# x read once for quantising, a ring of two weight blocks, and later evictions in the layer norm stage, in an attention and int8 projection kernel on eight cores

**Trace summary.** The page is one execution under the profiler, slowest core; times in us unless marked ns, Lnnn a source line. Parts: engine busy times, 40 slices in busy tenths (PEclk is TensorE's granted clock), DMA queues, the critical chain, the costliest instruction groups (busy, mean ns, idle before and its releaser), DMA issues.

```text
span 3517.5 us, 72304 instructions; the slowest of 8 cores (3476.4 to 3517.5 us)
## 1 busy us (share of the span) xinstructions
PE 3271.4 (93%) x25728; PEld 1926.7 (55%) x25728; DVE 1769.9 (50%) x3459; ACT 818.8 (23%) x1650; POOL 669.0 (19%) x923
## 2 busy tenths in 40 slices
PE   4999889888999999899999999999979899999999
PEld 4975546464646465655656656565534344444444
DVE  3755545554555555555555555555456344344434
ACT  3642222222222222223233333333222000000000
POOL 2213323332333333330000000001221200000000
PEclk9999999999999999999999999999999999999999
DMA  8579999999999999998777767787997655345533
GB/s 222 182 124 172 159 157 167 175 161 158 167 176 173 183 174 172 168 180 116 108 111 108 107 105 110 112 118 139 185 200 149 188 176 165 131 148 167 165 116 106
DMA packets 876157, 536.48 MB, mean 153 GB/s; under 512 B 675488, under 2 KB 743072, under 8 KB 875808
## 3 DMA queue, kind: packets, MB, share of 16 engines
q1 hardware_dynamic: 792640, 333.12, 49.2%
q0 software_dynamic: 83168, 198.75, 29.1%
HBM read 338.72 MB, written 83.89 MB: 120 GB/s over the span
## 4 chain that ended last, share of the span: by engine, by line
PE 62%; DMA 22%; SPq 9%; DVE 3%; issue 3%; ACT 1%; POOL 1%; DVEq 0%; ACTq 0%; POOLq 0%
PE pj_ps L614 23%; PE pj_ps L609 21%; DMA pt_big<-p_big 11%; PE pj_ps L605 6%; DMA qt<-qb 5%; PE o_ps L658 5%; PE s_ps L637 4%; SPq L338 3%; DMA pt_sm<-p_sm 3%; SPq L341 3%; DVE ngm L837 1%; PE o_ps L574 1%; DMA out<-xst 1%; PE pj_ps L574 1%; SPq L348 1%
## 5 line engine op out<-in xcount | busy, mean ns | idle before, releaser
L609 PE MATMUL pj_ps<-xT,W 128*128 128x512 bf16 x5760 | 1320.1, 383 | 0.0
L609 PEld LDWEIGHTS pj_ps<-xT,W 128*128 128x128 bf16 x5760 | 564.7, 99 | 653.9 <-issue 26.6
L837 DVE TENSOR_REDUCE ngm<-s_ps 128x1 f32<-128x128 f32 (+15 forms) x512 | 661.2, 1291 | 54.5 <-DVE s_ps L835 2.5
L861 DVE SCALAR_TENSOR_TENSOR at_st<-o_ps,rcp,bvt 128x128 f32<-128x128 f32 x512 | 179.2, 350 | 765.0 <-PE o_ps L658 755.8
L744 ACT ACTIVATE p_big<-s_ps,ngm 128x1024 bf16<-128x1024 f32 (+7 forms) x256 | 189.5, 740 | 1195.6 <-DVE ngm L837 748.5
L605 PEld LDWEIGHTS pj_ps<-W,xT 128*128 128x128 bf16 x7680 | 446.2, 99 | 19.7 <-issue 1.6
L605 PE MATMUL pj_ps<-W,xT 128*128 128x128 bf16 x7680 | 456.7, 221 | 0.0
L614 PE MATMUL pj_ps<-xT 128*128 128x512 bf16 x2048 | 455.7, 383 | 0.0
L416 POOL DMA_DIRECT2D W<-wqkv x256 | 140.4, 554 | 1646.0 <-PE pj_ps L609 1124.2
L614 PEld LDWEIGHTS pj_ps<-xT 128*128 128x128 bf16 x2048 | 201.9, 99 | 243.4 <-issue 10.2
L658 PE MATMUL o_ps<-v,pt_big 128*128 128x128 bf16 x3200 | 236.1, 220 | 105.2 <-DMA pt_big<-p_big 103.5
(11 more groups left out here) (71 smaller groups left out, 2139.3 us busy)
## 6 DMA issues: line engine op xcount, KB each, us to landing
W<-wqkv POOLq DMA_DIRECT2D x256, 256.0 KB, 5.1
xp<-x POOLq DMA_DIRECT2D x128, 512.0 KB, 7.0
x_pc<-x SPq DMA_DIRECT2D x64, 512.0 KB, 8.2
s_at<-at_st SPq DMA_DIRECT2D x512, 64.0 KB, 3.4
xT<-wf POOLq DMA_DIRECT2D x128, 256.0 KB, 5.0
xst<-x SPq DMA_DIRECT2D x110, 256.0 KB, 2.7
ast<-s_at SPq DMA_DIRECT2D x110, 256.0 KB, 3.2
out<-xst SPq DMA_DIRECT2D x110, 256.0 KB, 2.0
```

The source lines that it names most:

```text
L609: ins = pe.matmul(ps[:], W[:, w, k, :], xT[:, 4 * tc:4 * tc + 4, k, :], start=(k == 0), stop=(k == NK - 1))
L837: v.reduce_max(ngm[:, n % 4:n % 4 + 1], s_ps[:, base:base + nl], AXX, negate=True).then_inc(mx_done, 1)
L861: v.scalar_tensor_tensor(at_st[n % 3][:], o_ps[n % 2][:, 0:128], rcp[:, n % 4:n % 4 + 1], bvt[g % 2][:], ALU.mult, ALU.add).then_inc(o_don ...
```

**Old kernel.**

- time, median of 3 executions: 3536.23 us (3511.91 to 3616.09)
- the profiled execution: 3519.1 us, span of its slowest core 3517.5 us
- spans of the eight cores: 3476.4 to 3517.5 us, granted clock 0.979 to 0.986
- PE busy: 3271.4 us (93% of the span)
- DVE, ACT, POOL busy: 1769.9, 818.8, 669.0 us
- PE busy in 0 to 100 us and in 100 to 200 us: 53.10 and 97.95 us
- DMA moved: 536.48 MB, mean 153 GB/s
- POOL: xp<-xp,nmean,rstd x128: 1200 ns each
- POOL: xp<-x issues: 128, of 512 KB, the first at 252.2 us, the last at 1561.4 us

**Task.**

```python
def _layernorm(x, axis=-1, eps=1e-5):
    m = jnp.mean(x, axis=axis, keepdims=True)
    v = jnp.var(x, axis=axis, keepdims=True)
    return (x - m) / jnp.sqrt(v + eps)

# x: (8, 2048, 4096) f32, one batch row on each core; 32 heads of 128, 16 heads of k and v
def _L0_attn_ref(x, Wq, bq, Wk, bk, Wv, bv):
    q = (x @ Wq.T + bq).reshape(B, T, N_HEADS, HEAD_DIM)
    k = (x @ Wk.T + bk).reshape(B, T, N_KV_HEADS, HEAD_DIM)
    v = (x @ Wv.T + bv).reshape(B, T, N_KV_HEADS, HEAD_DIM)
    ...
    scores = jnp.einsum('bgkqd,bkld->bgkql', q, k) * SCALE
    scores = jnp.where(causal, scores, jnp.float32(-jnp.inf))
    w = jax.nn.softmax(scores, axis=-1)
    out = jnp.einsum('bgkql,bkld->bgkqd', w, v)
    ...

def _L0_ffn_ref(x, w_int8, weight_scale, matmul_out_scale):
    xf = x.astype(jnp.float32)
    x_scales = jnp.max(jnp.abs(xf), axis=-1, keepdims=True) / 127.0
    x_int8 = jnp.clip(jnp.round(xf / x_scales), -128, 127).astype(jnp.int8)
    x_scales_h = x_scales[..., 0].astype(jnp.float16)
    y = jnp.einsum('mk,nk->mn', x_int8.reshape(-1, K), w_int8, preferred_element_type=jnp.int32)
    y = (y.astype(jnp.float32).reshape(B, S, -1) * matmul_out_scale[0]).astype(jnp.float16)
    return y * weight_scale * x_scales_h[:, :, None]

xn = _layernorm(x, axis=-1)
x = x + _L0_attn_ref(xn, ...) + _L0_ffn_ref(xn, ...)
```

**Patch.** The quantising goes from eight slots for a tile (four pieces read for the maxima, the same four read again for the rounding, each 512 KB) to 24 half slots: the tile is read once, in eight pieces of 256 KB at most one per half slot, normalised in place, held in four buffers, and rounded once the scale is there. The two more buffers take the place of one weight block, so the ring has two blocks, and block b is loaded when block b-2 has been used. GpSimd now goes by half slots, on the semaphore of the scores. The last group's order of blocks is k, q, q, v, with its last two blocks in places that the quantising has left. In the layer norm stage VectorE evicts a tile's projections five tiles of statistics later, not three. In the last stage GpSimd stores and loads strips ahead of the last four tiles' loads.

```diff
--- before.py
+++ after.py
@@ -30,8 +30,11 @@
 N_SLOTS = FFN0 + NB * NT
 N_ITEMS = 512
 LAST_TC = (0, 3, 1, 2)
-Q_STEP0 = 6
-N_STEPS = 8 * NT
+LAST_KINDS = (0, 2, 3, 1)
+Q_PERIOD = 24
+Q_LOAD = (4, 5, 6, 7, 12, 13, 14, 15)
+Q_NORM = (7, 9, 15, 17)
+Q_ROUND = (20, 22, 24, 26)
 F_POOL = 18
 FFN_ORDER = ([(0, t) for t in range(8)] + [(1, t) for t in range(8)]
              + [(1, t) for t in range(8, 16)] + [(0, t) for t in range(8, 16)]
@@ -42,7 +45,7 @@
 
 def slot_of(g, kind, tc):
     if g == NG - 1:
-        return 16 * (g - 1) + 4 * tc + kind
+        return 16 * (g - 1) + 4 * tc + LAST_KINDS.index(kind)
     if kind == 3:
         return 16 * (g - 1) + 12 + LAST_TC.index(tc)
     return 16 * (g - 1) + 4 * kind + tc
...
@@ -63,9 +66,9 @@
     b = 4 * (g - 1) + kind
     if b == 0:
         return 4
-    if g == NG - 1 and kind == 3:
-        return 3
-    return (b - 1) % 3
+    if g == NG - 1 and kind >= 2:
+        return kind
+    return (b - 1) % 2
 
 
 def w_use(g, kind):
@@ -79,6 +82,11 @@
     head, j = r // 16, r % 16
     qt = j // 2 if j % 2 == 0 else 15 - j // 2
     return g, head, qt
+
+
+def q_at(hs, h):
+
+    return [(t, c) for t in range(NT) for c in range(len(hs)) if Q_PERIOD * t + hs[c] == h]
 
 
 def x_slot(i):
@@ -146,12 +154,12 @@
 
     A0 = R0 + 1376
     W = at("W", [128, 5, NK, 128], BF16, A0)
-    A1 = A0 + 3 * 8192
-    xp = [at(f"xp{i}", [128, 1024], F32, A1 + 4096 * i) for i in range(2)]
-    qb = [at(f"qb{i}", [128, 1024], BF16, A1 + 8192 + 2048 * i) for i in range(2)]
-    qt_sb = [at(f"qt{i}", [128, 8, 128], BF16, A1 + 12288 + 2048 * i) for i in range(2)]
-    qX = [at(f"qX{i}", [128, T], BF16, A1 + 8192 + 4096 * i) for i in range(2)]
-    A2 = A1 + 16384
+    A1 = A0 + 2 * 8192
+    xp = [at(f"xp{i}", [128, 1024], F32, A1 + 4096 * i) for i in range(4)]
+    qb = [at(f"qb{i}", [128, 1024], BF16, A1 + 16384 + 2048 * i) for i in range(2)]
+    qt_sb = [at(f"qt{i}", [128, 8, 128], BF16, A1 + 20480 + 2048 * i) for i in range(2)]
+    qX = [at(f"qX{i}", [128, T], BF16, A1 + 16384 + 4096 * i) for i in range(2)]
+    A2 = A1 + 24576
     kT1 = at("kT1", [128, T], BF16, A2)
     v1 = at("v1", [128, NT, 128], BF16, A2 + 4096)
     p_big = at("p_big", [128, 2048], BF16, A2 + 8192)
...
@@ -381,14 +389,10 @@
                 store_at(n)
                 if n % 32 == 31 and n // 32 + 2 < NG:
                     load_bv(n // 32 + 2)
-
-                step = (n + 3) // 2 - 1 - Q_STEP0
-                if 0 <= step < N_STEPS and step % 8 >= 4:
-                    m = 4 * (step // 8) + step % 8 - 4
-                    if n % 2 == 1:
-                        transpose_xq(m)
-                    else:
-                        store_xq(m)
+                for t, c in q_at(Q_ROUND, n):
+                    store_xq(4 * t + c)
+                for t, c in q_at(Q_ROUND, n + 2):
+                    transpose_xq(4 * t + c)
                 if n == 477:
                     load_ws(0)
                 if n == 480:
@@ -423,36 +427,28 @@
                                  x_pc[x_slot(i)][:], nmean[:, tt:tt + 1], rstd[:, tt:tt + 1],
                                  ALU.add, ALU.mult).then_inc(np_done, 1)
 
-            def load_xp(step):
-                t, r = step // 8, step % 8
-                c = r % 4
-                if step >= 2:
-                    u = step - 2
-                    if u % 8 < 4:
-                        gp.wait_ge(p1_done, 4 * (u // 8) + u % 8 + 1)
-                    else:
-                        gp.wait_ge(qb_done, 4 * (u // 8) + u % 8 - 3)
-                gp.dma_start(out=xp[step % 2][:],
-                             in_=x[t * 128:(t + 1) * 128, c * 1024:(c + 1) * 1024]
-                             ).then_inc(xp_ld[step % 2], 16)
-
-            def quant_step(step):
-                t, r = step // 8, step % 8
-                buf = xp[step % 2]
-                gp.wait_ge(xp_ld[step % 2], 16 * (step // 2 + 1))
-                gp.tensor_scalar(buf[:], buf[:], nmean[:, t:t + 1], rstd[:, t:t + 1],
+            def load_xp(t, i):
+                c = i // 2
+                if t >= 1:
+                    gp.wait_ge(qb_done, 4 * (t - 1) + c + 1)
+                gp.dma_start(out=xp[c][:, i % 2 * 512:(i % 2 + 1) * 512],
+                             in_=x[t * 128:(t + 1) * 128, i * 512:(i + 1) * 512]
+                             ).then_inc(xp_ld[c], 16)
+
+            def norm_xp(t, c):
+                gp.wait_ge(xp_ld[c], 32 * (t + 1))
+                gp.tensor_scalar(xp[c][:], xp[c][:], nmean[:, t:t + 1], rstd[:, t:t + 1],
                                  ALU.add, ALU.mult).then_inc(pn_done, 1)
-                if r < 4:
-                    return
-                m = 4 * t + r - 4
-                gp.wait_ge(pn_done, step + 1)
+
+            def round_xp(t, c):
+                m = 4 * t + c
                 gp.wait_ge(inv_done, t + 1)
-                gp.tensor_scalar(buf[:], buf[:], inv_all[:, t:t + 1], MAGIC,
+                gp.tensor_scalar(xp[c][:], xp[c][:], inv_all[:, t:t + 1], MAGIC,
                                  ALU.mult, ALU.add).then_inc(pq_done, 1)
                 gp.wait_ge(pq_done, m + 1)
                 if m >= 2:
                     gp.wait_ge(qt_ld, 16 * (m - 1))
-                gp.tensor_scalar(qb[m % 2][:], buf[:], -MAGIC, 1.0,
+                gp.tensor_scalar(qb[m % 2][:], xp[c][:], -MAGIC, 1.0,
                                  ALU.add, ALU.mult).then_inc(qb_done, 1)
 
             def load_wf(nb, j, c):
@@ -487,35 +483,37 @@
             for c in range(4):
                 load_w(1, 0, c)
             gp.wait_ge(tile_done, NT)
-            for c in range(4):
-                load_w(1, 1, c)
-            for S in range(FFN0):
-                if S >= 1:
-                    gp.wait_ge(pj_done, S)
-                b = S // 4 + 2
-                if b < 58:
-                    load_w(b // 4 + 1, b % 4, S % 4)
-                if S == 224:
-                    for c in range(4):
-                        load_w(NG - 1, 2, c)
-                if 212 <= S < 216:
-                    load_w(NG - 1, 3, S - 212)
-                step = S - Q_STEP0
-                if step == -1:
-                    load_xp(0)
-                if 0 <= step < N_STEPS:
-                    if step + 1 < N_STEPS:
-                        load_xp(step + 1)
-                    quant_step(step)
-                if 228 <= S < 232:
-                    for c in range(4):
-                        load_wf(0, S - 228, c)
-                if S == 232:
-                    gp.wait_ge(xq_st[0], 16 * 32)
-                    gp.wait_ge(xq_st[1], 16 * 32)
-                if 232 <= S < 240:
-                    for c in range(4):
-                        load_xq(S - 232, c)
+            for h in range(2 * FFN0):
+                gp.wait_ge(sc_done, h + 1)
+                b = h // 8 + 1
+                if b < 58 and h % 8 < 4:
+                    if b >= 3:
+                        gp.wait_ge(pj_done, 4 * (b - 1))
+                    load_w(b // 4 + 1, b % 4, h % 8)
+                if h == 400:
+                    gp.wait_ge(qb_done, 4 * NT)
+                if 400 <= h < 416 and h % 8 >= 4:
+                    load_w(NG - 1, 2 + (h - 400) // 8, h % 8 - 4)
+                for t, i in q_at(Q_LOAD, h):
+                    load_xp(t, i)
+                for t, c in q_at(Q_NORM, h):
+                    norm_xp(t, c)
+                for t, c in q_at(Q_ROUND, h):
+                    round_xp(t, c)
+                if 456 <= h < 464:
+                    if h == 456:
+                        gp.wait_ge(pj_done, 228)
+                    for c in range(2 * (h % 2), 2 * (h % 2) + 2):
+                        load_wf(0, (h - 456) // 2, c)
+                if 464 <= h < 480:
+                    if h == 464:
+                        gp.wait_ge(xq_st[0], 16 * 32)
+                        gp.wait_ge(xq_st[1], 16 * 32)
+                        gp.wait_ge(pj_done, 232)
+                    if h == 472:
+                        gp.wait_ge(pj_done, 236)
+                    for c in range(2 * (h % 2), 2 * (h % 2) + 2):
+                        load_xq((h - 464) // 2, c)
             for f in range(F_POOL + 2):
                 gp.wait_ge(pj_done, FFN0 + f)
                 if f < 4:
...
@@ -862,12 +860,9 @@
                                        rcp[:, n % 4:n % 4 + 1], bvt[g % 2][:],
                                        ALU.mult, ALU.add).then_inc(o_done, 1)
 
-            def absmax(step):
-                t, c = step // 8, step % 8
-                if c >= 4:
-                    return
-                v.wait_ge(pn_done, step + 1)
-                v.reduce_max(stat[:, c:c + 1], xp[step % 2][:], AXX,
+            def absmax(t, c):
+                v.wait_ge(pn_done, 4 * t + c + 1)
+                v.reduce_max(stat[:, c:c + 1], xp[c][:], AXX,
                              apply_absolute_value=True).then_inc(p1_done, 1)
                 if c < 3:
                     return
```

(23 more changed lines are left out.)

**Effect.** New time over old: 0.9521, so faster.

The kernel after took 3359.15 us (median of 4 executions, 3346.88 to 3449.76) against 3529.93 us before; the ratio is 0.9521, 95% interval 0.9456 to 0.9586, or 169 us less.

The account below looks back on a forecast made before the run. TensorE was taken to bound the kernel, held back by DMA. From about 3520 us, 135 us in the quantising stretch and 0 to 5 us in layer norm, less a little for collisions, gave 3400 us; no range, the rival 3530 us.

Parts of the forecast that it names:

- The term for the quantising stretch: First 386 half slots, while x is quantised: 1776 us at 4.6 us each, against 1911 before, 135 us saved.
- collisions of transposes: Whole kernel: a little of the gain is lost to them, giving 3400 us from about 3520 us.
- What held the kernel before: Quantising stretch: TensorE bounds but stands 122.5 us for transposes of the probabilities (300 to 1600 us); clock 0.96 to 0.98.
- two-block ring: Weight loads: four half slots between a block's last issue and its use, against 5.3 us landing; no wait expected.
- A DMA share near 0.91 is short of saturation: Quantising over 384 half slots: 4.1 of 4.5 us DMA work each, so a pace of 4.6 us per half slot.
- the x pieces fall in half slots without a weight piece: Quantising stretch: the 256 KB pieces of x avoid the weight pieces; supports 4.6 us per half slot, no separate size.
- The saving by bytes: Quantising stretch: 64 of 128 reads of x go, 2.8 us each, so 180 of 448 us of DMA work.
- The later evictions give 0 to 5 us: Layer norm stage: later evictions let statistics of tile 4 run ahead, 0 to 5 us gained.
- The rival: Share near 0.91 still delays transposes; GpSimd issues weights late, 3 us lost at 56 blocks, 3530 us; no chance given.

Follow-up runs that it names:

- both edits: Kernel before without the second reads of x and with the weight piece issued half a slot later: 3431.6 to 3457.8 us, ratio 0.9772.

**Why the prediction was right, and where its reason was wrong.**

The prediction was 3400 us, from 3520 us; measured were 3359 us, from 3530 us, a ratio of 0.9521. The direction and the place of the gain were right; the gain was 169 us where 120 us was forecast. The term for the quantising stretch came out close, 149 us where 135 us was forecast, but by a rule that does not hold, and the 15 us that the prediction took off for collisions of transposes did not show. That the stretch came out so near is in part luck.

**What held the kernel before: right.** The prediction named TensorE standing for DMA transposes of the probabilities while x is quantised. These waits fell from 139.2 to 30.9 us, PE's busy time fell by 48 us as the clock rose from 0.980 to 0.989, and together that is the difference of the spans (155.6 us). TensorE never waited for a weight block of the two-block ring, as forecast.

**The main cause.** The kernel before put more transfers into a few half slots than could be done beside the transposes that TensorE needs some 8 us after their issue: a 512 KB piece of x 0.6 us after a weight piece, in every slot of the quantising, and in half of them a rounded piece to be transposed and stored. One such place, of GpSimd and then of SyncE, whose transpose of the rounded piece took 3.98 us to issue:

```profile
1000.68 0.58 POOL L416 DMA_DIRECT2D W<-wqkv  x1 [7.70 <-PE pj_ps L609]
1001.26 0.54 POOL L435 DMA_DIRECT2D xp<-x  x1
```

```profile
1001.00 2.27 SPq L338 DMA_TRANSPOSE pt_big<-p_big  x1
1003.36 1.23 SPq L341 DMA_TRANSPOSE pt_big<-p_big  x1
1004.69 0.57 SPq L325 DMA_DIRECT2D s_at<-at_st  x1
1005.42 3.98 SPq L348 DMA_TRANSPOSE qt<-qb  x1
```

The change took half of the reads away and set the others apart, and either alone gives more than half of the gain. The kernel before with only the second reads left out was 94 us faster (ratio 0.9734), most of it in the half slots that lost their reads (5.21 to 4.48 us). The kernel after with every piece read twice, so with all the bytes of the one before but in the new schedule, with pieces of 256 KB and at most one of x in a half slot, was 110 us faster than before (ratio 0.9686). By the traces, of the 149 us between half slots 0 and 400 the reads are worth 98 us taken away first and 59 us taken away last; the new schedule is worth 90 and 51 us. With the second reads left out, a tile's 16 half slots still took 5.0 us more than 16 half slots after the quantising, and 4.8 us of these fell on the seven where the remaining x pieces are issued beside weight pieces and the last two rounded pieces of a tile are transposed and stored. That it is their meeting that costs is shown by the kernel after with the x pieces moved into the half slots of the weight pieces: the same bytes, 100 us slower, of which 5.3 us a tile fell where rounded pieces meet the two as well, and 1.7 us where they do not. Which of the three kinds of transfer costs most there was not taken apart.

**"A DMA share near 0.91 is short of saturation": the step that failed.** The prediction turned the DMA engines' mean share into a pace, and gave credit to spreading the quantising over 384 half slots. The share came out as computed (0.90 to 0.91) and the pace nearly so (4.55 us for 4.6), but the one does not follow from the other. With the kernel after squeezed back into 16 half slots a tile, the share was 1.01 and 0.97 and the time the same within the noise (3350.6 and 3368.9 us, 15.8 us of waits from 300 to 1600 us). With the pieces of x moved beside the weight pieces, the bytes unchanged, the share fell to 0.84 and the kernel was 100 us slower than after (ratio 0.9802), its largest loss a half slot of 9.5 us where weight pieces, x pieces and the rounded pieces' transposes and stores met. The prediction did say that the x pieces fall in half slots without a weight piece, but gave this no price of its own; it is worth these 100 us. What counts is whether the work of a few half slots fits into them; room elsewhere does not help a transpose that is due now. The Trainium skill, in Perfetto Trace Analysis, section "Identifying the Most-Contended Engine", says that for DMA the HBM utilization is to be used and not occupancy, as 16 engines make occupancy misleading. These traces agree in that a share of 1.01 went with 4.53 us for a half slot and one of 0.84 with up to 5.0 us (120 in 600 us); no run here tests HBM utilization as a measure.

**The saving by bytes: right in kind, but not the whole.** The prediction put the entire gain of the stretch down to 180 us less DMA work and wrote 135 us. The bytes alone do not carry it: the kernel after with every piece read twice moves what the kernel before moves (536.5 MB) and took 3402 us, 47 us more than after and some 110 us less than before. With all bytes in place, issuing only the weight piece half a slot later in the kernel before gave 47 us (ratio 0.9865). That and leaving out the second reads together gave no more than the missing reads alone (ratio 0.9772 and 0.9734): they mend the same half slots. With pieces of 512 KB in the same weight-free half slots the kernel after took some 30 us more by the medians and 10 us more between half slots 0 and 400 by the traces, with intervals that just overlap, so the size of the pieces is a small part and their place the larger one.

**"The later evictions give 0 to 5 us": wrong in sign.** They took away one wait of 7.1 us (tile 4) and brought 11 waits for evictions, 18.8 us; TensorE's busy time from 100 to 200 us fell from 97.95 to 83.77 us. With four buffers the first unit of a tile needs the eviction of the tile four before it, and that now comes after the statistics of the tile behind it (of tile 5 for tile 4), while VectorE stood 44.9 us in 13 waits for ScalarE's square root (60 to 225 us). Putting the evictions back moved the first row maximum from 218.7 to 211.4 us.

**The rival did not come.** It had GpSimd issue weights late, 3 us for each of 56 blocks. The wait for a weight block after the first tiles is absent from the waits of the kernel after. GpSimd stood for the transposes of the rounded x for 1.0 us in all from 300 to 1500 us, against 17.0 us before.

**The DMA engines' shared use.** In every kernel here the transposes are issued by SyncE and the pieces of x and of the weights by GpSimd, and the pieces delay the transposes: where they met, a SyncE issue took 3.72 us instead of 1.2 and the data came 3.10 us late. The Trainium skill, DMA: Bandwidth & Descriptors, section "Issuing engines are not separate DMA queues", says that transfers run on the same 16 DMA engines and interleave whichever engine started them; the trace agrees.

**What stays open.** The gains of 7.4 us between half slots 400 and 480 and of 8.5 us after them were not tested. The size of a piece is not settled within the noise. The kernel before with both edits still takes 5.24 us in the half slots of the steps that read. Its loss sits in the seven half slots around its four reads, where the last two rounded pieces are transposed and stored; half slots 4 to 8 of the same cycle take 4.44 us. The weight piece, issued 3.7 us ahead of the x piece, may still be under way there. The rate of reading alone does not explain it: the kernel after with two reads moves x at the same rate, in 256 KB pieces, and took 4.72 us. Whether the weight piece, the rounded piece or the size of the x piece makes the rest was not tested.

**What to carry to other kernels.**

Where one engine waits for short transfers with a fixed slack, count the DMA work due in each stretch as long as that slack, and not the mean share of a stage: of two kernels with the same bytes, the one with at most one piece of x or of the weights in a half slot beat the one with two pieces in some and none in others by 100 us. Take away reads first where they meet other pieces, and set bulk pieces into the slots that have none. When a consumer is moved later to let a producer run ahead, check how many buffers lie between the two: here two tiles more used up the slack of four buffers and cost 7 us by the traces.

**What the runs showed of the hardware that was not expected.**

- In the kernel after squeezed into 16 half slots a tile, the DMA engines' share stood at 0.97 to 1.01 for 1200 us, with 157 to 166 GB/s, and TensorE waited for transfers in only 15.8 us of the 1300 us from 300 us on.
- The issue of a transpose of the large items' probabilities on SyncE took 1.23 us in the median in the kernel after. In the kernel before it took 1.42 us in the median, over 2.8 us in a tenth of them and 5.90 us at most (300 to 1500 us). In the kernel with x beside the weight pieces, 2.62 and 3.72 us were seen where both had just been issued; in the kernel after, 2.36 us once beside a weight piece alone.
- After a wait of TensorE of 3.10 us and one of 1.17 us, 16 matmuls that take 3.62 us elsewhere took 4.87 us, at a granted clock of 0.76 from 1271 to 1278 us. In the stretches with many such waits the granted clock was 0.96 to 0.98, in those without 0.99 to 1.00: with the 108 us of waits, 48 us of busy time went.
